# One transformer layer with a 64-expert FFN on one core: weight copies in fours, the first row loads on ScalarE's queue

## The chip, the cores and the metric

The kernel runs on one core of one Trainium2 chip. The time is the device time of one execution in microseconds; the median of three runs is given. The engines are TensorE (PE), VectorE (DVE), ScalarE (ACT), GpSimd (POOL) and SyncE (SP), which here only issues DMAs.

## What is computed

```
x = x + attn(bi_wkv(x, side, side, w, u, cond))      # 4 x 256 tokens, width 256
x = x + ffn(bi_wkv(x, side, side, w2, u2, cond))

def ffn(x):                                          # 1024 tokens as rows, 64 experts, top 8
    logits = x @ gate_weight.T
    probs = softmax(logits); routing_weights, selected = top_k(probs, 8), normalised
    for each expert e:
        gate, up = split(x @ gate_up_weights[e])     # 256 -> 2 x 96
        out = (silu(gate) * up) @ down_weights[e]    # 96 -> 256
        acc += combine[:, e] * out
```

All 1024 tokens are routed to 8 of 64 experts each. The change touches only how the FFN's operands reach the core.

## The kernel before

**Layout.** The kernel is written by hand: each engine has its own list of instructions and waits on semaphores. The attention runs in 16 rounds, and the routing of the six earlier blocks of 128 tokens is woven into it. What concerns the change begins at about 268 us.

**Scattering the rows.** Every token's row (256 values, its weight, its number: 1040 bytes) is scattered by GpSimd with indirect DMAs into `slot_rows` in HBM, where each expert has a range of its own. The last two blocks (`LAST`) are sent pick by pick, from pick 7 down to pick 0, and each pick j has a semaphore `last_sent[j]`. A token's picks are in falling order of the expert's number, so the experts' ranges become complete from the front: experts 0 and 1 (tile 0) can be read when `last_sent[0]` and `last_sent[1]` are in, experts 2 and 3 when the next two are, and so on.

**The expert loop.** The work is cut into 96 double tiles `d`, each of 2 x 64 rows of two experts (`SEQ` gives their order). Tiles 0 to 27 are the first rows of the experts 2d and 2d+1; tiles 28 to 91 are the further rows of whichever experts have more than 64, found by a table that VectorE makes at run time (`tile_table`, whose last step raises `rows_ready`); tiles 92 to 95 are those of the experts 56 to 63. Tiles 0 to 3 (`SINGLES`) are groups by themselves, after that a group is two tiles, so there are 50 groups. For each group TensorE turns the rows (`turn_rows`), VectorE copies them to `xg`, TensorE multiplies with gate and up (`gate_up`), ScalarE and VectorE form the activation, TensorE turns it (`turn_act`) and multiplies with down (`down`), ScalarE copies the result out and GpSimd scatters it to `pair_rows`. From group 4 on the steps of three groups are interleaved; groups 0 to 3 go one after another. VectorE does the steps of `tile_table` between the singles, and the last one in group 5 (`TABLE_AT`).

**The loads.** SP's list sets the order of the DMAs. `load_two(i)` copies the weights of experts 2i and 2i+1 (2 x 128 x 640 floats, 655 KB; called pair i here) into their place in `wts`; four experts, so two pairs, count on one semaphore `wts_ld[i // 2]`. 32 pairs are copied in all. How many may be copied early depends on what still lies in that memory: `free_projected` (10 pairs) once the projections are done, `free_scored` (13) once the scores are, four more after the attention's output, the rest between the row loads; pair 27 (`free_kept`) must also wait for `rows_ready`, as the table lies there. `load_rows(d, ...)` copies the rows of tile d with two DMAs into one of ten buffers `xrow`; from tile 10 on it waits until tile d-10 has been used (`act_ready`).

The copies of `x2tm` on ScalarE put the residual in order for the end of the kernel; TensorE makes their input and waits for all four of them before it turns tile 0.

Of the kernel before, what the change touches and what calls it, by code (L numbers as in the profile page):

```python
# [31 lines left out]
def adaln_attn_ffn(nc, x_t, side_t, cond, wu_t, wq_l, wk_l, wv_l, wq_t, wv_t, wgd_l, wo_l, gw_t, experts, out):  # L32
# [3 lines left out]
    NTB = NT // P  # L36
# [6 lines left out]
    EW = experts.shape[2]  # L43
# [3 lines left out]
    TOPK = 8  # L47
# [3 lines left out]
    CAP = NT  # L51
    HALF = NT // 2
    R = P // 2
# [4 lines left out]
    LOADS = 16  # L58
    PER = NE // LOADS
# [7 lines left out]
    slot_d = nc.dram_tensor("slot_rows", [NE * CAP, RW], F32, kind="Internal").ap()  # L67
    pair_d = nc.dram_tensor("pair_rows", [NPAIR, C], F32, kind="Internal").ap()

    with ExitStack() as ctx:  # L70
# [13 lines left out]
        o = 0  # L84
# [45 lines left out]
        w_off = o  # L130
# [4 lines left out]
        hf = at("hf", [P, 2, CC, T], take(4 * KIB))  # L135
        hh = at("hh", [P, 2, CC, T], take(4 * KIB), F32R)
        hl = at("hl", [P, 2, CC, T], take(4 * KIB), F32R)
        free_projected = (o - w_off) // (2 * EW * 4)
        k0 = take(8 * KIB)
        qoff = take(8 * KIB)  # L140
        free_scored = (o - w_off) // (2 * EW * 4)
        ek = at("ek", [P, CC, T], take(2 * KIB))
        ekv = at("ekv", [P, CC, T], take(2 * KIB))
        euk = at("euk", [P, CC, T], take(2 * KIB))
# [5 lines left out]
        v01 = take(16 * KIB)  # L150
        wo_sb = at("wo_sb", [P, H, C], take(16 * KIB))
        r2 = take(20 * KIB + 128)
        free_kept = (o - w_off) // (2 * EW * 4)
        r1 = take(16 * KIB)
        ei_row, ei_off = (at(n, [P, NE, NMORE], take(NE * NMORE * 4)) for n in ("ei_row", "ei_off"))
        assert o <= w_off + NE * EW * 4
        o = w_off + NE * EW * 4
# [53 lines left out]
        wts = at("wts", [P, NE * EW], w_off)  # L211
        x2tm = at("x2tm", [P, NTB, C], 8 * KIB)
        o = 16 * KIB
# [8 lines left out]
        o = spare  # L222
# [144 lines left out]
        def _(sp):  # L367
# [38 lines left out]
                    sp.dma_start(first_rows, zero[0:R].unsqueeze(1).to_broadcast([R, NE, RW])).then_inc(zeroed, 16)  # L406


            def load_two(i):
                sp.dma_start(wts[:, 2 * i * EW:2 * (i + 1) * EW].rearrange("p (e n) -> p e n", e=2),  # L410
                             experts[2 * i:2 * i + 2].rearrange("e p n -> p e n")).then_inc(wts_ld[2 * i // PER], 16)

            def load_rows(d, first):
                if d >= NROW:
# [3 lines left out]

            sp.wait_ge(proj_done, len(order))
            for i in range(free_projected):  # L420
                load_two(i)
            sp.wait_ge(scores, 3 * NU)
            for i in range(free_projected, free_scored):
                load_two(i)
            sp.wait_ge(h2_full, NB)
            sp.wait_ge(out_done, NB + TB)
            next_two = free_scored + 4
            for i in range(free_scored, next_two):
                load_two(i)
            for i in range(2):  # L430
                sp.wait_ge(sent[i], sent_ahead(LAST[i]))
            base_of = {}
            for d in range(NDBL):
                if d < SINGLES:
                    sp.wait_ge(last_sent[2 * d], 16 * len(LAST))
                    sp.wait_ge(last_sent[2 * d + 1], 16 * len(LAST))
                if d == 3:
                    sp.wait_ge(x2_turned, NTB // 2)
                j = SEQ[d]
                if j < FIXED:  # L440
                    load_rows(d, [slice((2 * j + h) * CAP, (2 * j + h) * CAP + R) for h in range(2)])
                else:
                    m = j - FIXED
                    if m == 0:
                        sp.wait_ge(rows_ready, 1)
                    if m % AHEAD == 0:
                        _, r16 = nc.values_load_multi_w_load_instructions(
                            t_rows[0:1, 2 * m:2 * (m + AHEAD)], engines=[SP_ENGINE], min_val=0, max_val=NE * CAP - R,
                            skip_runtime_bounds_check_because="each is 0 or an expert's base plus at most its row count less one tile")
                        for k in range(AHEAD):  # L450
                            base_of[m + k] = r16[2 * k:2 * k + 2]
                    load_rows(d, [bass.ds(r, R) for r in base_of[m]])
                if (d < SINGLES - 1 or d >= 2 * SINGLES) and next_two < FIXED:
                    if d >= 2 * SINGLES and next_two % 2 == 0:
                        sp.wait_ge(wts_ld[next_two // 2 - 2], wts_landing)
                    if next_two == free_kept:
                        sp.wait_ge(rows_ready, 1)
                    load_two(next_two)
                    next_two += 1
            sp.wait_ge(dn_done, group_of[LAST_EXTRA] + 1)  # L460
            for r in range(TOPK):
                last = NDBL - TOPK // 2 + r // 2
# [159 lines left out]
        def _(act):  # L622
# [68 lines left out]
            def load_table(func, i):  # L691
                nc.scalar.activation(scrap[:, i:i + 1], tf[:, 0:1], func)
# [121 lines left out]
            for t in LAST:  # L814
                fill_rows(t)
            load_table(ACT.Silu, 2)
            def copy_turned(a):
                n = len(GROUPS[a])
                act.wait_ge(at_done, a + 1)
                if a >= 1:  # L820
                    act.wait_ge(dn_done, a)
                copy(aT[0:I, 0:n, :], ps[0:I, 4, 0:n * P].rearrange("p (k t) -> p k t", k=n)).then_inc(at_copied, 1)
# [24 lines left out]
            def copy_down(g):  # L847
                for d in GROUPS[g]:
# [16 lines left out]
                        act.wait_ge(dn_done, group_of[FIRST_EXTRA + m - NCOPY] + 1)  # L865
                    copy(copy_dn[m % NCOPY][0:I], wts[0:I, bass.ds(dn_off[m] + CC * I2, C)]).then_inc(dn_copied, 1)

            for k in range(NTB // 2):
                act.wait_ge(x2_turned, k + 1)
                copy(x2tm[:, 2 * k:2 * k + 2, :], ps[:, 6 + k % 2, :].rearrange("p (t c) -> p t c", t=2)).then_inc(x2_copied, 1)  # L870

            for g in range(SINGLES):
                silu(g)
                copy_turned(g)
                copy_out(g)
# [897 lines left out]
```

## Time and profile before

| | |
|---|---|
| median of 3 runs | 538.07 us (533.5 to 541.74) |
| profiled execution | 538.07 us, span 536.3 us |
| TensorE busy | 462.9 us (86% of the span) |
| VectorE, ScalarE, GpSimd busy | 340.8, 311.2, 213.0 us |
| mean granted clock of TensorE | 0.94 of full speed |
| DMA | 79.49 MB, mean 148 GB/s |
| expert weights | 32 copies of 640 KB (of 1024 bytes) by SP |
| rows of tiles | 192 copies by SP, two for each tile |

A share of busy time is a mean over stages with different limits; the rows further down are of single stretches. "Idle before <- X" in a timeline is how long the engine stood still ahead of that instruction and what ended it. A DMA's issue on a queue (SPq) is not its transfer: the landing comes later and is given apart.

### The profile page before, as it was taken

The numbers are of one execution on the slowest core, as the hardware profiler recorded it, in microseconds if no ns is written. First come the engines' busy times: TensorE is split into PE (matmuls) and PEld (weight loads), VectorE is DVE, ScalarE is ACT, GpSimd is POOL, SyncE is SP. The second block draws the span as 40 slices with busy tenths as digits, with TensorE's granted clock in tenths as the row PEclk, the third lists the DMA queues.
The fourth block names the chain that finished last, engine by engine and source line by source line (L and its number), as shares of the span: only waits on it lengthen the run. The fifth ranks groups of instructions, "written<-read, shape, count | busy, mean of one in ns | idle before, by whom it ended". The sixth has DMA issues, their size and how long they took to land.

```text
span 536.3 us, 10226 instructions
## 1 busy us (share of the span) xinstructions
PE 462.9 (86%) x3049; PEld 340.8 (64%) x3049; DVE 340.8 (64%) x1108; ACT 311.2 (58%) x854; POOL 213.0 (40%) x224
## 2 busy tenths in 40 slices
PE   3887999999989799999989726876989999999675
PEld 1467767787778777878866612544767677776322
DVE  4968587588398489389589735522456666666143
ACT  4556786787676879777987701122355555555300
POOL 0344111014011571102578774124456665566600
PEclk9997999999999999999999765689999999999979
DMA  7930773000030220200299966899445554542297
GB/s 268 417 137 20 161 160 79 2 0 1 6 75 2 80 81 22 59 2 0 81 319 408 338 194 189 236 327 323 117 131 152 153 152 147 161 138 54 52 396 290
DMA packets 47318, 79.49 MB, mean 148 GB/s; under 512 B 8266, under 2 KB 31127, under 8 KB 46880
## 3 DMA queue, kind: packets, MB, share of 16 engines
q1 hardware_dynamic: 39584, 61.90, 37.9%
q0 software_dynamic: 7680, 16.93, 8.7%
q8 instruction: 26, 0.43, 0.3%
q14 instruction: 28, 0.23, 0.1%
HBM read 56.54 MB, written 26.44 MB: 155 GB/s over the span
## 4 chain that ended last, share of the span: by engine, by line
PE 50%; DVE 14%; ACT 14%; DMA 11%; issue 5%; SPq 3%; POOL 2%; DVEq 0%; POOLq 0%; ACTq 0%
PE ps L1668 11%; PE ps L1372 8%; PE ps L1497 6%; PE ps L1689 6%; ACT lg L687 4%; DMA wts<-in_experts_dram 3%; ACT lg L630 3%; DMA pairs<-pair_rows 3%; DVE lg L1013 3%; PE ps L1420 2%; PE ps L1368 2%; SPq L417 2%; PE ps L1370 2%; PE ps L1369 2%; POOL slot_rows L609 2%
## 5 line engine op out<-in xcount | busy, mean ns | idle before, releaser
L616 POOL DMA_INDIRECT pair_rows<-eout,dest x93 | 91.7, 986 | 78.8 <-ACT eout L630 48.0
L1668 PE MATMUL ps<-wts,xg 128*64 (+1 forms) x512 | 79.5, 363 | 6.8 <-DVE xg L1290 5.5
L687 ACT ACTIVATE lg<-lg,mneg 128x128 f32<-128x128 f32 (+1 forms) x128 | 56.4, 443 | 26.0 <-DVE mneg L1013 26.0
L1668 PEld LDWEIGHTS ps<-wts,xg 128*64 128x64 f32 x512 | 52.3, 150 | 24.4 <-issue 12.1
L1306 DVE SCALAR_TENSOR_TENSOR aact<-sact,xrow,ps 128x96 f32<-128x96 f32 x96 | 26.0, 310 | 61.0 <-ACT sact L829 59.0
L537 POOL DMA_INDIRECT slot_rows<-rows,pair_slot x48 | 48.9, 1020 | 34.6 <-issue 23.5
L829 ACT ACTIVATE sact<-ps 128x192 f32<-128x192 f32 (+1 forms) x50 | 16.2, 324 | 67.4 <-PE ps L1668 66.3
L1497 PE MATMUL ps<-oT,wo_sb 128*128 128x256 f32 x240 | 54.4, 380 | 0.0
L1689 PE MATMUL ps<-wts,aT 96*64 96x256 f32 (+1 forms) x256 | 52.3, 400 | 1.9 <-ACT aT L630 1.9
L1372 PE MATMUL ps<-ident,xrow 128*128 128x128 f32 x192 | 34.9, 302 | 16.9 <-DMA xrow<-slot_rows 16.9
L1290 DVE COPY xg<-ps 128x512 f32<-128x512 f32 (+1 forms) x50 | 33.0, 660 | 25.6 <-PE ps L1372 25.2
L1497 PEld LDWEIGHTS ps<-oT,wo_sb 128*128 128x128 f32 x240 | 44.6, 190 | 6.2 <-ACT oT L630 0.7
L1668 PE MATMUL ps<-copy_gu,xg 128*64 128x192 f32 x256 | 48.5, 332 | 0.0
L630 ACT ACTIVATE lg<-lg,rinv 128x128 f32<-128x128 f32 (+1 forms) x128 | 45.9, 449 | 0.8 <-DVE rinv L1021 0.8
L1372 PEld LDWEIGHTS ps<-ident,xrow 128*128 128x128 f32 x192 | 21.2, 147 | 38.4 <-issue 28.6
L630 ACT ACTIVATE eout<-ps 128x512 f32<-128x512 f32 (+1 forms) x47 | 27.9, 593 | 26.8 <-PE ps L1689 26.3
L1013 DVE CUSTOM_DVE_ANT_0 lg<-ps,bm 128x128 f32<-128x128 f32 (+1 forms) x128 | 36.9, 351 | 10.1 <-PE ps L1453 9.5
L1368 PE MATMUL ps<-hh,wqh 128*128 128x256 f32 x128 | 37.4, 292 | 1.6 <-DVE kl L972 1.6
L1369 PE MATMUL ps<-hl,wqh 128*128 128x256 f32 x128 | 36.2, 283 | 0.0
L1370 PE MATMUL ps<-hh,wql 128*128 128x256 f32 x128 | 36.2, 282 | 0.0
L497 POOL TENSOR_TENSOR eukv<-euk,vT 128x512 f32<-128x512 f32 x8 | 10.2, 1272 | 64.8 <-ACT euk L665 48.8
L503 POOL TENSOR_TENSOR df<-df,euk 128x512 f32<-128x512 f32 x7 | 9.0, 1281 | 67.3 <-DVE df L954 67.3
(234 smaller groups left out, 1179.0 us busy)
## 6 DMA issues: line engine op xcount, KB each, us to landing
wts<-in_experts_dram SPq DMA_DIRECT2D x32, 640.0 KB, 8.4
xrow<-slot_rows SPq DMA_DIRECT2D x192, 65.0 KB
pairs<-pair_rows SPq DMA_DIRECT2D x16, 512.0 KB, 11.1
slot_rows<-zero SPq DMA_DIRECT2D x1, 4160.0 KB, 24.0
wT<-in_wq_t_dram SPq DMA_DIRECT2D x4, 512.0 KB, 6.9
wq_raw<-in_wq_l_dram SPq DMA_DIRECT2D x1, 2048.0 KB, 15.2
wo_sb<-in_wo_l_dram SPq DMA_DIRECT2D x1, 2048.0 KB, 20.6
bm<-bias_rows SPq DMA_DIRECT2D x4, 512.0 KB, 3.5
```

The lines of the kernel that those rows point to most:

```text
L537: nc.gpsimd.indirect_dma_start(out=slot_d, out_offset=bass.IndirectOffsetOnAxis(ap=pair_slot[:, t, k:k + 1], axis=0), in_=r[:, k, :], in_o ...
L616: nc.gpsimd.indirect_dma_start(out=pair_d, out_offset=bass.IndirectOffsetOnAxis(ap=dest[:, d:d + 1], axis=0), in_=out_rows(d), in_offset=N ...
L630: copy = lambda o_, i_, s=1.0: nc.scalar.activation(o_, i_, ACT.Copy, scale=s)
L687: ins = nc.scalar.activation(t, t, ACT.Exp, bias=mneg[:, u % 2, c:c + 1], scale=-1.0, accum_out=rsum[:, u % 2, c:c + 1])
L1013: ins = V.tensor_tensor_reduce(t, s, m, 1.0, FLT_BIG, ALU.add, ALU.min, mneg[:, u % 2, c:c + 1])
L1368: nc.tensor.matmul(o_, a[0], b_[0], start=start, stop=False)
L1369: nc.tensor.matmul(o_, a[0], b_[1], start=False, stop=False)
L1370: return nc.tensor.matmul(o_, a[1], b_[0], start=False, stop=stop)
L1372: T_ = lambda o_, i_, n=P: nc.tensor.transpose(o_, i_, ident[0:n, 0:n])
L1497: ins = nc.tensor.matmul(ps[:, 7, m * T:(m + 1) * T], wo_sb[:, n * G + h, m * P:(m + 1) * P], oT[:, h, :], start=(n == 0 and m == 0 and h ...
L1668: ins = nc.tensor.matmul(ps[h * R:(h + 1) * R, 2 + u % 2, k * I2:(k + 1) * I2], xg[u % 2][:, k, cc, h * R:(h + 1) * R], moving, start=(cc ...
L1689: ins = nc.tensor.matmul(ps[h * R:(h + 1) * R, 6 + a % 2, k * C:(k + 1) * C], aT[0:I, k, h * R:(h + 1) * R], moving, start=True, stop=True)
```

## The change

Weights are now copied four experts at a time: `load_kept(i)` issues two copies of two experts, and all counts (`free_projected`, `free_scored`, `free_kept`) are in quads: 5, 6 and 13. After the attention's output SP issues two quads. Then it waits for the last scatters pick by pick and issues a quad after picks j = 1, 3 and 5. The rows of tiles 0 to 3 are no longer loaded by SP but by ScalarE (`load_first_rows`): tile 0's ahead of the four copies of `x2tm`, those of tiles 1 to 3 each ahead of that tile's `silu`. SP begins with tile 4 and issues a quad after every odd tile from 5 to 13; ahead of each it waits until the quad before it has landed, and ahead of quad 13 also for `rows_ready`.

```
-            def load_two(i):
-                sp.dma_start(wts[:, 2 * i * EW:2 * (i + 1) * EW].rearrange("p (e n) -> p e n", e=2),
-                             experts[2 * i:2 * i + 2].rearrange("e p n -> p e n")).then_inc(wts_ld[2 * i // PER], 16)
+            def load_kept(i):
+                for e in range(i * PER, (i + 1) * PER, 2):
+                    sp.dma_start(wts[:, e * EW:(e + 2) * EW].rearrange("p (e n) -> p e n", e=2),
+                                 experts[e:e + 2].rearrange("e p n -> p e n")).then_inc(wts_ld[i], 16)
...
             sp.wait_ge(out_done, NB + TB)
-            next_two = free_scored + 4
-            for i in range(free_scored, next_two):
-                load_two(i)
+            for i in range(free_scored, free_scored + 2):
+                load_kept(i)
+            next_kept = free_scored + 2
             for i in range(2):
                 sp.wait_ge(sent[i], sent_ahead(LAST[i]))
+            for k in range(TOPK):
+                sp.wait_ge(last_sent[k], 16 * len(LAST))
+                if k % 2 and k < TOPK - 1:
+                    load_kept(next_kept)
+                    next_kept += 1
+            sp.wait_ge(x2_turned, NTB // 2)
             base_of = {}
-            for d in range(NDBL):
-                if d < SINGLES:
-                    sp.wait_ge(last_sent[2 * d], 16 * len(LAST))
-                    sp.wait_ge(last_sent[2 * d + 1], 16 * len(LAST))
-                if d == 3:
-                    sp.wait_ge(x2_turned, NTB // 2)
+            for d in range(SINGLES, NDBL):
...
-                if (d < SINGLES - 1 or d >= 2 * SINGLES) and next_two < FIXED:
-                    if d >= 2 * SINGLES and next_two % 2 == 0:
-                        sp.wait_ge(wts_ld[next_two // 2 - 2], wts_landing)
-                    if next_two == free_kept:
+                if d % 2 == 1 and next_kept < LOADS:
+                    sp.wait_ge(wts_ld[next_kept - 1], wts_landing)
+                    if next_kept == free_kept:
                         sp.wait_ge(rows_ready, 1)
-                    load_two(next_two)
-                    next_two += 1
+                    load_kept(next_kept)
+                    next_kept += 1
...
+            def load_first_rows(d):
+                act.wait_ge(last_sent[2 * d], 16 * len(LAST))
+                act.wait_ge(last_sent[2 * d + 1], 16 * len(LAST))
+                for h in range(2):
+                    e = 2 * SEQ[d] + h
+                    nc.scalar.dma_start(xrow[d][h * R:(h + 1) * R], slot_d[e * CAP:e * CAP + R, :]).then_inc(rows_ld[d], 16)
...
+            load_first_rows(0)
             for k in range(NTB // 2):
...
             for g in range(SINGLES):
+                if g:
+                    load_first_rows(g)
                 silu(g)
```

On SP, the instructions around the last scatters, before (a tile's rows are `xrow`, with the buffer's number; `last_sent0` and its like are the scatters of the picks):

```order
L417 DMA xrow_167<-slot_rows 64x260 [waits last_sent0,last_sent1,sent1,sent0]
L417 DMA xrow_167<-slot_rows 64x260
L410 DMA wts<-in_experts_dram 128x2x640
L417 DMA xrow_168<-slot_rows 64x260 [waits last_sent3,last_sent2]
L417 DMA xrow_168<-slot_rows 64x260
L410 DMA wts<-in_experts_dram 128x2x640
L417 DMA xrow_169<-slot_rows 64x260 [waits last_sent5,last_sent4]
```

and now:

```order
L411 DMA wts<-in_experts_dram 128x2x640 [waits last_sent0,last_sent1,sent1,sent0]
L411 DMA wts<-in_experts_dram 128x2x640
L411 DMA wts<-in_experts_dram 128x2x640 [waits last_sent3,last_sent2]
L411 DMA wts<-in_experts_dram 128x2x640
L411 DMA wts<-in_experts_dram 128x2x640 [waits last_sent5,last_sent4]
L411 DMA wts<-in_experts_dram 128x2x640
L418 DMA xrow_171<-slot_rows 64x260 [waits x2_turned,last_sent7,last_sent6]
```

Two weight copies stand in the place of each tile's rows and its one copy. On SP a little later, from tile 8 to tile 11 (buffers 175, 176, 167, 168), now:

```order
L411 DMA wts<-in_experts_dram 128x2x640 [waits wts_ld11]
L411 DMA wts<-in_experts_dram 128x2x640
L418 DMA xrow_175<-slot_rows 64x260 x2
L418 DMA xrow_176<-slot_rows 64x260 x2
L411 DMA wts<-in_experts_dram 128x2x640 [waits rows_ready,wts_ld12]
L411 DMA wts<-in_experts_dram 128x2x640
L418 DMA xrow_167<-slot_rows 64x260 [waits act_ready]
L418 DMA xrow_167<-slot_rows 64x260
L418 DMA xrow_168<-slot_rows 64x260 [waits act_ready]
```

The wait for `rows_ready` stands ahead of the rows of tile 10; before, it stood behind those of tile 15. On ScalarE, from the copies of `x2tm` to tile 1, before:

```order
L630 ACTIVATE x2tm<-ps 128x512 [waits x2_turned] x4
L829 ACTIVATE sact<-ps 128x96 [waits gu_done]
L630 ACTIVATE aT<-ps 96x128 [waits at_done]
L630 ACTIVATE eout_first<-ps 128x256 [waits dest_ready,dn_done]
L829 ACTIVATE sact<-ps 128x96 [waits act_ready,gu_done]
```

and now:

```order
L823 DMA xrow_167<-slot_rows 64x260 [waits last_sent1,last_sent0]
L823 DMA xrow_167<-slot_rows 64x260
L631 ACTIVATE x2tm<-ps 128x512 [waits x2_turned] x4
L837 ACTIVATE sact<-ps 128x96 [waits gu_done]
L631 ACTIVATE aT<-ps 96x128 [waits at_done]
L631 ACTIVATE eout_first<-ps 128x256 [waits dest_ready,dn_done]
L823 DMA xrow_168<-slot_rows 64x260 [waits last_sent3,last_sent2]
L823 DMA xrow_168<-slot_rows 64x260
L837 ACTIVATE sact<-ps 128x96 [waits act_ready,gu_done]
```

The rows of tile 1 are now issued behind the copy of tile 0's output (`eout_first`), and likewise those of tiles 2 and 3 behind the outputs of tiles 1 and 2.

## Rows read from the trace of the kernel before

**Rows 1.** Chain of waits in order of time: start us, us, what.
```profile
324.96 5.64 DMA slot_rows<-rows,pair_slot
...
364.43 8.07 DMA xrow<-slot_rows
```
**Rows 2.** Busy times of three stretches: us, engines, TensorE's clock, DMA share, GB/s.
```profile
311.00:331.00 20.00, 8.21 (x32) 3.31 (x32) 7.77 (x13) 1.81 (x6) 13.73 (x14) 0.52 0.69 209
...
338.00:372.00 34.00, 25.70 (x188) 16.73 (x184) 12.41 (x42) 7.77 (x19) 9.49 (x10) 0.84 1.01 312
372.00:385.00 13.00, 12.46 (x106) 8.88 (x108) 5.40 (x18) 4.30 (x10) 5.30 (x7) 0.87 0.54 151
```
**Rows 3.** Timeline of SP's queue: start us, us, engine, line, operation.
```profile
319.54 1.23 SPq L417 DMA_DIRECT2D xrow<-slot_rows  x2
...
353.10 1.16 SPq L417 DMA_DIRECT2D xrow<-slot_rows  x2
```
**Rows 4.** Timeline of ACT, PE and DVE from the x2tm copies to rows_ready.
```profile
305.57 0.58 ACT L630 ACTIVATE x2tm<-ps 128x512 f32<-128x512 f32 x1
...
308.21 0.60 ACT L630 ACTIVATE x2tm<-ps 128x512 f32<-128x512 f32 x1 [0.26 <-PE ps L1372]
...
317.29 0.66 PE L1372 MATMUL ps<-ident,xrow 128*128 128x128 f32 x2 [9.12 <-DMA xrow<-slot_rows]
318.54 1.55 PE L1668 MATMUL ps<-wts,xg 128*64 128x192 f32 x8 [0.58 <-DVE xg L1290]
...
322.77 0.38 ACT L630 ACTIVATE eout_first<-ps 128x256 f32<-128x256 f32 x1 [1.22 <-PE ps L1689]
...
323.16 0.69 PE L1372 MATMUL ps<-ident,xrow 128*128 128x128 f32 x2 [0.44 <-DMA xrow<-slot_rows]
...
331.45 1.55 PE L1668 MATMUL ps<-wts,xg 128*64 128x192 f32 x8 [2.21 <-DVE xg L1290]
...
340.93 1.97 PE L1372 MATMUL ps<-ident,xrow 128*128 128x128 f32 x8
341.05 0.38 ACT L630 ACTIVATE eout<-ps 128x256 f32<-128x256 f32 x1 [1.22 <-PE ps L1689]
...
344.01 0.28 DVE L1277 CAST t_rows<-ps 128x128 int32<-128x128 f32 x1
```
**Rows 5.** Timeline of PE: turns of the rows of groups 8 to 12.
```profile
355.92 0.67 PE L1372 MATMUL ps<-ident,xrow 128*128 128x128 f32 x2 [1.84 <-DMA xrow<-slot_rows]
...
361.51 0.44 PE L1372 MATMUL ps<-ident,xrow 128*128 128x128 f32 x2 [0.63 <-DMA xrow<-slot_rows]
...
366.82 0.44 PE L1372 MATMUL ps<-ident,xrow 128*128 128x128 f32 x2 [1.97 <-DMA xrow<-slot_rows]
...
372.54 0.44 PE L1372 MATMUL ps<-ident,xrow 128*128 128x128 f32 x2 [2.38 <-DMA xrow<-slot_rows]
...
377.08 0.66 PE L1372 MATMUL ps<-ident,xrow 128*128 128x128 f32 x4
```
**Rows 6.** Chain of waits, two groups in a row of the later loop.
```profile
380.27 0.81 PE ps L1372 x6
...
383.39 0.81 PE ps L1372 x6
```
**Rows 7.** Weight copies from issue to landing: first two pairs, then pair 20 (338.7).
```profile
L410 SPq DMA_DIRECT2D wts<-in_experts_dram x2: 372/422/472, 268.5 to 268.9; - x2
DMA to landing us min/median/max: 4.0/4.8/5.6
...
L410 SPq DMA_DIRECT2D wts<-in_experts_dram x1: 586/586/586, 338.7 to 338.7; - x1
DMA to landing us min/median/max: 4.6/4.6/4.6
```
**Rows 8.** Scatters from issue to landing: two at 308 us, then those of 345 to 375 us.
```profile
DMA to landing us min/median/max: 2.4/2.6/2.8
...
DMA to landing us min/median/max: 6.5/6.9/7.3
```

## What I predict, and why

> **What bounds the kernel now.** I read the time around the chain of waits first, then the chain in order of time, then a table of busy times by stretch, and last the timelines of the engines between 305 and 385 us, since the diff touches nothing that runs outside them except which of the early expert weights are copied when. A "pair" below is one copy of the weights of two experts (655 KB), a "quad" two pairs that count on one semaphore, d a double tile of gathered rows, g a group of tiles.
>
> From 377 us on TensorE is the bound: a group takes 3.12 us, start to start [rows 6], and it goes on like that to the end of the expert loop. Groups 12 to 49 cannot be moved by this change otherwise than as a block: what counts is when group 12 starts, 377.08 us [rows 5]. Ahead of that three things take turns. From 311 to 331 us the core waits for the last scattered rows: the chain has a 5.64 us wait for the last scatter [rows 1], with the DMA engines 69% busy [rows 2]. From 317.3 to 341.4 us four single tiles go one after another through TensorE, VectorE and ScalarE, 5.86 us each (317.29 to 323.15, the end of the copy of its output) [rows 4]; the rows of the next tile are nearly always there before the tile ahead has finished. From 338 to 372 us the DMA engines are full (share 1.01) [rows 2] and the rows of a group queue behind the weights that SP issued ahead of them: the second halves of groups 8 to 11 start at 355.92, 361.51, 366.82 and 372.54 us [rows 5], 5.5 us apart, so 2.4 us more than TensorE needs; in the chain the last of these waits is 8.07 us of a row load [rows 1].
>
> **The change, part by part.** I carry one sum: the new start of group 12, less 377.08.
>
> *Rows 0 to 3 go from SP to ScalarE's queue.* The instruction order shows that load d=1 now stands behind the output copy of tile 0, d=2 behind that of tile 1, d=3 behind that of tile 2. The copy waits for the tile's last matmul. So a load that used to be in flight during the tile before it now starts only after it, and four tiles and three loads form one string. The nearest row for such a load is d=1 on SP: issue starts at 319.54, TensorE takes the rows at 323.16, so L = 3.62 us, with 1.23 us of it the two issues [rows 3, 4]. That is the lower bound for one load. The upper one comes from the full stretch: the rows of tile 15, issued from 353.10 us on behind a queue of weights, were taken at 361.51, 8.4 us later [rows 3, 5]; and a scatter needs 6.9 us from issue to landing there, against 2.6 us at 308 us [rows 8]. No row here shows a DMA issued by ScalarE; the two issues are taken at SP's 1.2 us. d=1 is issued at about 324 us into two quads, so I take 5.0; d=2 and d=3 meet one quad each and I take 4.0, near the lower end, as the row at 3.62 had a pair right behind it. Sum of the three: 13.0 us (10.9 to 25.2).
>
> The Trainium skill (DMA: Bandwidth & Descriptors, Queues, rings and completion order) says that each DMA engine goes round the queue rows that have work, a packet from each, and that SP and ScalarE have a row each. By it the loads on ScalarE's queue would not stand behind SP's weights and all three would cost about 3.6. The trace speaks against taking that whole: the scatters, on a queue of their own, were slowed from 2.6 to 6.9 us by the full engines [rows 8].
>
> Row 0 first: its load waits for the scatters of picks 7 and 6, as before, and starts at about 312 us. ScalarE now also holds the four copies of x2tm behind it; these ran from 305.57 to 308.81 before, 3.24 us [rows 4]; now they end at about 316.4, and TensorE, which waits for them, is ready for row 0 then. The rows arrived at 317.29, so the delay of the copies is hidden by 0.9 us and costs nothing. But SP, with no row load to issue first, sends a whole quad at the same moment. 0 to 4 us for the contention; I take 1.0.
>
> *Weights go in quads, earlier.* SP sends three quads (pairs 16 to 21) between the last scatters, where it sent three pairs (17 to 19). That is 2 MB more, some 6 us of the engines at 312 GB/s, in a stretch with about 6 us of idle DMA time (31% of 20 us) [rows 2]. The last scatter may land two or three us later than 330.6. It costs nothing: SP's rows 4 and up then start at about 333 instead of 332, and TensorE, held up by the singles, wants them only at 354.
>
> *New waits on SP.* Before, SP waited for the quad before the last, so two could be in flight; now each quad waits until the one ahead has landed, and behind it on SP stand the rows of the next two tiles. And the wait for rows_ready moves: it stood at tile 15, where the value had been there for 10 us (344.3 against 354.3); it now stands ahead of quad 13, at tile 9. rows_ready is written by VectorE in group 5 (344.29 us, 3.36 after TensorE starts the turns of group 4 at 340.93) [rows 4], so behind the singles. SP will have sent quads 11 and 12 by 342 and be through with tile 9 by 346; then it stands still, and the rows of tile 10 and all later ones with it, until the singles are done. Who waits: TensorE for group 7 (tiles 10, 11).
>
> The duration Q of one quad from issue to landing, alone: the first two pairs at 268 us landed at 268.9 + 5.6, so 6.0 after the first issue; a pair alone in this loop took 4.6, and a second one adds 2.0 (that same pair of copies) to 2.7 (the 5.45 us per two pairs of the full stretch) [rows 5, 7]. Q is 6.0 to 7.3; I take 6.6, as row loads and scatters run beside it.
>
> *The sum.* Row 0 at TensorE 317.3 + 1.0 = 318.3. Four tiles, 4 x 5.87 = 23.5, and 13.0 of loads: the copy of tile 3 ends at 354.8 (before 341.43, the last of [rows 4]'s copies with its 0.38). TensorE starts group 4 half a us before that, 354.3, as before, and rows_ready is there at 354.3 + 3.36 = 357.7. Then quads 13, 14 and 15, each issued when the one ahead has landed: 3 x 6.6 = 19.8, to 377.5. The rows of tiles 14 and 15 stand right behind quad 15 on the same queue and land about 0.4 later, so the second half of group 9 starts at 377.9. Before, the last such wait was at 372.54 in group 11, and group 12 started 4.54 later, one group at the low clock in between included (granted clock 0.87 of full speed from 372 to 385 us) [rows 2]; so group 10 starts at 382.4 and group 12, 6.24 later, at 388.7. After quad 15 no wait for weights is left, and SP issues two tiles of rows in some 2.5 us against 3.12 for a group. 388.7 - 377.08 = **11.6 us** later. As a formula: contention of row 0 + loads + 3Q - 22.2 = 1.0 + 13.0 + 19.8 - 22.2.
>
> What is hidden: VectorE's table steps, which held tile 2 back by 1.6 us before (TensorE waited 2.21 us for its xg, 0.58 for tile 0's) [rows 4], now fall into the waits for the loads; the string above is built from undisturbed tiles, so that is in it. Pair 12 goes out at 298 instead of 284 us and pair 16 at 312 instead of 298; both are used after 350. The end of the kernel, from the extra tiles on, keeps its length.
>
> The profiled execution took 538.07 us, with 536.3 of span, and is itself the median of the three. So 538.07 + 11.6 = **549.7 us**, 2.2% more. A measurement of this kernel tells from no change only what is over about 2%.
>
> **Rivals.**
>
> *The loads slip past the weights.* If ScalarE's queue gets its turns regardless of SP's weights, every load costs 3.62 and row 0 nothing: 0 + 10.9 + 19.8 - 22.2 = 8.5, or 546.6 us; with Q at 6.0 it is 6.7 and 544.8 us. For it: d=1 needed only 3.62 beside a pair. Against: the scatters' 6.9 us [rows 8], and the 5.64 us of the last one at 325 us [rows 1]. 40%, and it ends within 2%. (By the round of the queues that the Trainium skill describes on the page named above, this is the case that would come.)
>
> *The loads queue as the scatters did.* With 7.3 us for each load and 2 or more for row 0, the sum is 2 + 22 + 20.5 - 22.2 = 22.3, 560 us. For it: full DMA engines whenever a quad is in flight; against: between quad 12's landing (349) and rows_ready nothing is in flight but rows, and d=3 falls near there. 17%.
>
> *The weights were the bound, and they come earlier: faster.* At 331 us 12 pairs were left before and 10 are left now, and SP need not hold them until tile 8 (338 us). If the single tiles were over in time, quads 11 to 15 could run from 335.5 at the full stretch's 5.45 us and the last land at about 363, with group 12 some 8 us earlier: 530 us. The place where it decides is the string of singles: by the formula the change only gains if loads and 3Q together stay under 22.2, so with Q at 5.45 each load would have to take under 2.0 us, when the two issues alone take 1.2 and the shortest load seen 3.6. 3%.
>
> *The moved wait doesn't bind.* If rows_ready were there before SP comes to it, quads 13 to 15 would follow from 349 us on, and group 12 would start at about 381, +4, 542 us. It would need rows_ready 8 us ahead of my sum, and with loads at 3.62 it comes at 354.3 at the earliest, so it has no chance of its own; but it says what the place of that wait costs: 4 to 8 us.
>
> **How the numbers follow.** My own sum, loads of 4 to 6 us, has 40%; slipping past 40%; queueing 17%; faster 3%. The forecast is my sum, 549.7. It lies right at the 2% line (548.8), so of its 40% some 33 go to slower and 7 to no change; with 17 from queueing and 3 of the slipping case that makes 0.53 slower, 0.44 within 2%, 0.03 faster. Range: from 542 (the slipping case with Q at 6.0 and some spread of the runs, 533.5 to 541.7 before) to 560.
>
> **What the profile after will show.** ScalarE's row loads between the output copies of the singles; single tiles starting 9 to 11 us apart instead of 5.5 to 7; the last single's copy at about 355 (351 to 362); SP waiting 8 to 10 us for VectorE's t_rows just ahead of a weight copy; TensorE waiting for rows at groups 7, 8 and 9 some 6.6 us apart, and never again; a group time of 3.12 from there. I am wrong if a load issued by ScalarE takes much under 3.6 us from issue to use, if rows_ready comes before 350, or if group 7 does not wait.

## The result, and the profile after

The changed kernel took 555.13 us (median of 4, 553.62 to 557.92) against 536.81 us: the ratio is 1.037 (95% interval 1.029 to 1.045), 18 us slower. A second comparison, with other runs of both, gave 551.38 against 537.84 us, 1.026 (1.020 to 1.032). Against the 2% that the prediction took as the least that can be told from no change, the first is clear of it and the second just reaches across. The profiled execution took 550.61 us, 12.5 us more than that of the kernel before.

That profile was early by chance; the timed runs of the change took 553.6 to 557.9 us. The reason makes the rest readable. SP's first weight copy, ahead of which the change touches nothing, starts at 268.46 us before and at 267.19 after, and between 267.2 and 273.4 us in the twelve profiles of this study. So I count from that copy (**W**). At the other end, from the start of group 12 to the end of the span, all twelve show 159.1 to 159.5 us. What a version does between these two points is thus one number, from W to group 12: 108.6 us before, 122.2 after, **13.6 us** more. A second profile of the changed kernel gives 121.0. The number has a spread of its own: rows_ready comes 92.6, 90.2 and 89.5 us after W in three profiles (the change, its second profile, e5) whose string of singles has the same instructions, so a difference of 1 to 3 us between two profiles shows little. And the kernel before has one profile only.

In the chain of the changed kernel (start us, us, what), single tiles and their row loads take turns from 310 us on; then come weights and, last, the rows of group 9. These answer to [rows 1]:

```profile
311.41 7.30 DMA xrow<-slot_rows
...
324.89 7.82 DMA xrow<-slot_rows
...
338.81 3.69 DMA xrow<-slot_rows
...
360.29 5.68 DMA wts<-in_experts_dram
...
366.40 6.07 DMA wts<-in_experts_dram
...
373.94 5.87 DMA xrow<-slot_rows
```

The timeline of ScalarE, its queue (ACTq) and TensorE, as in [rows 4]:

```profile
310.83 1.19 ACTq L823 DMA_DIRECT2D xrow<-slot_rows  x2
...
314.73 0.60 ACT L631 ACTIVATE x2tm<-ps 128x512 f32<-128x512 f32 x1 [0.26 <-PE ps L1383]
...
318.84 0.66 PE L1383 MATMUL ps<-ident,xrow 128*128 128x128 f32 x2 [4.15 <-DMA xrow<-slot_rows]
...
324.31 0.38 ACT L631 ACTIVATE eout_first<-ps 128x256 f32<-128x256 f32 x1 [1.22 <-PE ps L1700]
324.38 1.23 ACTq L823 DMA_DIRECT2D xrow<-slot_rows  x2
...
332.75 0.69 PE L1383 MATMUL ps<-ident,xrow 128*128 128x128 f32 x2 [8.48 <-DMA xrow<-slot_rows]
...
338.31 1.12 ACTq L823 DMA_DIRECT2D xrow<-slot_rows  x2
...
342.63 0.66 PE L1383 MATMUL ps<-ident,xrow 128*128 128x128 f32 x2 [4.43 <-DMA xrow<-slot_rows]
...
348.16 1.12 ACTq L823 DMA_DIRECT2D xrow<-slot_rows  x2
...
351.10 0.66 PE L1383 MATMUL ps<-ident,xrow 128*128 128x128 f32 x2 [3.05 <-DMA xrow<-slot_rows]
...
356.44 1.97 PE L1383 MATMUL ps<-ident,xrow 128*128 128x128 f32 x8
356.56 0.38 ACT L631 ACTIVATE eout<-ps 128x256 f32<-128x256 f32 x1 [1.22 <-PE ps L1700]
...
359.52 0.27 DVE L1288 CAST t_rows<-ps 128x128 int32<-128x128 f32 x1
```

Each load is issued as the copy of the tile before begins, and TensorE stands still until it lands: 8.4 us for tile 1 (324.38 to 332.75), 4.3 for tile 2, 2.9 for tile 3. The singles end at 356.9 instead of 341.4 us. The bracket in the rows of tiles 1 to 3 was 0.44 or absent before.

SP's queue, to be read beside [rows 3], and what SP waited for (us in total, times, longest):

```profile
334.75 0.89 SPq L411 DMA_DIRECT2D wts<-in_experts_dram  x2
335.69 2.50 SPq L418 DMA_DIRECT2D xrow<-slot_rows  x4
341.38 0.92 SPq L411 DMA_DIRECT2D wts<-in_experts_dram  x2
342.35 2.41 SPq L418 DMA_DIRECT2D xrow<-slot_rows  x4
359.88 1.57 SPq L411 DMA_DIRECT2D wts<-in_experts_dram  x2
...
365.99 0.89 SPq L411 DMA_DIRECT2D wts<-in_experts_dram  x2
...
372.49 0.89 SPq L411 DMA_DIRECT2D wts<-in_experts_dram  x2
```

```profile
SPq L458 <- DVE t_rows L1288: 15.1, 1, 15.1
SPq L411 <- DMA wts<-in_experts_dram: 8.2, 3, 3.2
```

The hole from 344.8 to 359.9 us is the wait for rows_ready. TensorE then meets it as waits for rows, in groups 7, 8 and 9 (beside [rows 5]), and goes on with group 10 and, last, group 12:

```profile
366.53 0.81 PE L1383 MATMUL ps<-ident,xrow 128*128 128x128 f32 x4 [1.13 <-DMA xrow<-slot_rows]
...
373.16 0.97 PE L1383 MATMUL ps<-ident,xrow 128*128 128x128 f32 x4 [3.29 <-DMA xrow<-slot_rows]
...
379.95 0.77 PE L1383 MATMUL ps<-ident,xrow 128*128 128x128 f32 x4 [1.81 <-DMA xrow<-slot_rows]
...
383.18 0.66 PE L1383 MATMUL ps<-ident,xrow 128*128 128x128 f32 x4
...
389.42 0.66 PE L1383 MATMUL ps<-ident,xrow 128*128 128x128 f32 x4
```

The table of stretches (us, PE, PEld, DVE, ACT, POOL, clock, DMA share, GB/s), beside [rows 2]: more is moved while the scatters run, and then the DMA engines are partly idle (shares of 0.58 and 0.16), where they were full before.

```profile
311.00:331.00 20.00, 5.75 (x23) 3.07 (x23) 2.00 (x5) 3.19 (x7) 11.90 (x12) 0.50 0.88 288
...
338.00:355.00 17.00, 6.61 (x28) 2.72 (x26) 7.06 (x14) 1.54 (x5) 2.95 (x2) 0.50 0.58 185
355.00:362.00 7.00, 6.64 (x36) 4.62 (x35) 3.74 (x14) 0.95 (x3) 0.98 (x1) 0.55 0.16 32
362.00:384.00 22.00, 15.23 (x127) 9.77 (x124) 6.51 (x23) 5.26 (x13) 5.90 (x6) 0.92 0.82 272
```

### The profile page after: what moved, and what is told of

It reads as the page before. It is cut to its first block, busy times and chain, and to the rows that moved or that the text cites. A ratio compares the mean times of both kernels' runs of the same rounds, so it can differ in the third digit from the quotient of the medians.

```text
span 548.8 us, 10231 instructions
## 1 busy us (share of the span) xinstructions
PE 457.7 (83%) x3049; PEld 336.6 (61%) x3049; DVE 340.7 (62%) x1108; ACT 311.3 (57%) x854; POOL 212.4 (39%) x224
## 4 chain that ended last, share of the span: by engine, by line
PE 51%; DVE 15%; ACT 14%; DMA 12%; issue 5%; SPq 1%; POOL 1%; ACTq 0%; DVEq 0%; POOLq 0%
PE ps L1679 12%; PE ps L1383 9%; PE ps L1700 7%; PE ps L1508 6%; DMA xrow<-slot_rows 4%; ACT lg L688 4%; DVE lg L1024 3%; ACT lg L631 3%; DMA pairs<-pair_rows 3%; PE ps L1431 2%; DMA wts<-in_experts_dram 2%; PE ps L1379 2%; PE ps L1381 2%; PE ps L1380 2%; PE ps L1424 2%
## 5 line engine op out<-in xcount | busy, mean ns | idle before, releaser
L1679 PE MATMUL ps<-wts,xg 128*64 (+1 forms) x512 | 77.7, 354 | 5.2 <-DVE xg L1301 3.8
L1679 PEld LDWEIGHTS ps<-wts,xg 128*64 128x64 f32 x512 | 51.2, 145 | 22.0 <-issue 11.9
L1383 PEld LDWEIGHTS ps<-ident,xrow 128*128 128x128 f32 x192 | 21.2, 147 | 48.0 <-issue 38.2
```

What stands on the lines that cost most here:

```text
L1383: T_ = lambda o_, i_, n=P: nc.tensor.transpose(o_, i_, ident[0:n, 0:n])
L1679: ins = nc.tensor.matmul(ps[h * R:(h + 1) * R, 2 + u % 2, k * I2:(k + 1) * I2], xg[u % 2][:, k, cc, h * R:(h + 1) * R], moving, start=(cc ...
```

## The experiments

All against the kernel before, with its runs on the same chip. "W to 12" is read from one profile of each as above; the ratios are of timed runs.

| version | W to 12 | against before | ratio (95%) |
|---|---|---|---|
| before | 108.6 | | |
| the change | 122.2, again 121.0 | +13.6, +12.4 | 1.037 (1.029 to 1.045), again 1.026 (1.020 to 1.032) |
| e1 rows 0 to 3 on SP again | 109.9 | +1.3 | 1.006 (1.003 to 1.010) |
| e2 only ScalarE's loads | 117.0 | +8.4 | 1.020 (1.014 to 1.026) |
| e3 two quads in flight | 124.2 | +15.6 | 1.031 (1.026 to 1.036) |
| e4 ScalarE one tile ahead | 111.9 | +3.3 | 1.011 (1.007 to 1.016) |
| e5 rows_ready later | 115.3 | +6.7 | 1.022 (1.016 to 1.029) |
| e6 one quad in the scatters | 115.9 | +7.3 | 1.019 (1.013 to 1.025) |
| e7 e1, SP free | 107.2 | -1.4 | 1.000 (0.996 to 1.003) |
| e8 e7, rows first | 105.3 | -3.3 | 0.997 (0.994 to 1.000) |
| e10 e8, last quads later | 100.1 | -8.5 | 0.991 (0.988 to 0.994) |

Against the line of 2%, the change in its first comparison and e3 are slower; the second comparison, e2, e5 and e6 reach across the line; e1, e4, e7, e8 and e10 lie within it. The two columns do not quite agree: in all eleven comparisons the medians of the timed runs lie 0.6 to 4.7 us further to the slow side than the distance from W does (e10 gains 5.9 us by them, 531.94 against 537.84, and not 8.5). The 108.6 us of the kernel before may be long by a part of that, or the other versions may reach W later; no run tells the two apart.

**e1, the loads back on SP.** In the loop over the last scatters:

```
             for k in range(TOPK):
                 sp.wait_ge(last_sent[k], 16 * len(LAST))
+                if k == TOPK - 1:
+                    sp.wait_ge(x2_turned, NTB // 2)
+                if k % 2:
+                    load_rows(k // 2, [slice((k - 1 + h) * CAP, (k - 1 + h) * CAP + R) for h in range(2)])
                 if k % 2 and k < TOPK - 1:
                     load_kept(next_kept)
                     next_kept += 1
-            sp.wait_ge(x2_turned, NTB // 2)
...
-            load_first_rows(0)
...
-                if g:
-                    load_first_rows(g)
```

> The changed kernel, but the rows of tiles 0 to 3 are loaded by SP again, each ahead of the quad that follows its scatters. Quads, their early places and the waits on SP stay. Theory A (the string of single tiles and row loads carries most of the loss, as it also delays rows_ready, on which SP stands at tile 9): the singles end near 343 us instead of 356.9, rows_ready comes near 347 instead of 359.7, SP's wait for it shrinks from 15 us to under 3, group 12 starts near 380 to 382 instead of 389.4, and the time is 8 to 15 us under the changed kernel's, 1.005 to 1.01 of the kernel before. Theory B (quads in the scatter stage and one quad in flight carry most of it): group 12 stays at 386 or later and the time over 1.02 of the kernel before.

SP's wait for rows_ready and the start of group 12 in e1:

```profile
SPq L461 <- DVE t_rows L1288: 1.0, 1, 1.0
```

```profile
377.65 0.66 PE L1383 MATMUL ps<-ident,xrow 128*128 128x128 f32 x4
```

The singles ended at 341.9 us, rows_ready came at 344.8 and SP waited 1.0 us for it. Of the 13.6 us, 12.3 were gone; group 12 came earlier than the 380 to 382 expected. What is left, the quads with one in flight and their early places, cost 1.3 us from W and 3.1 by the timed runs (groups 6 to 9 are 6.7 to 7.1 us apart there, but the stage starts with one quad less to move). Theory A holds, theory B falls.

**e2, ScalarE's loads alone**, in the kernel before, with its pairs and waits.

> The kernel before with one part of the change: the rows of tiles 0 to 3 are loaded by ScalarE, at the places of the change. Pairs, their places and the waits on SP are those before. The singles then form the same string, with loads of 3.6 to 5 us, and end near 353 us; rows_ready comes near 356. SP reaches its wait for it only after tile 15, when the rows of tiles 4 to 15 and pairs 20 to 26 are out, so five pairs are left, some 14 us of full DMA engines, to 371 us. Theory A in its plain form (each us of the string is lost): 9 to 12 us over the kernel before. Theory C (the string alone is hidden, since the full DMA engines held the groups back until 372.5 anyway, and it costs only with rows_ready ahead of tile 10): group 12 between 378 and 382, 1 to 5 us over the kernel before.

It cost 8.4 us from W and 10.0 by the timed runs: more than theory C allowed, and about what A said. The loads of tiles 1 to 3 took 5.8, 3.3 and 7.5 us, not 3.6 to 5. SP did not wait for rows_ready here. What I had left out is the ring of ten buffers: tile d can only be loaded when tile d-10 has been used, so SP, having issued pair 24 at 345.5 us, stood at tile 13 until tile 3's activation was made, and went on at 355.5. SP's wait in this profile, and TensorE's turns of tile 3 and of groups 4 to 8:

```profile
SPq L417 <- DVE aact L1318: 19.9, 7, 9.6
```

```profile
352.03 0.66 PE L1384 MATMUL ps<-ident,xrow 128*128 128x128 f32 x2 [7.55 <-DMA xrow<-slot_rows]
357.37 1.97 PE L1384 MATMUL ps<-ident,xrow 128*128 128x128 f32 x8
362.63 0.66 PE L1384 MATMUL ps<-ident,xrow 128*128 128x128 f32 x4
366.38 0.66 PE L1384 MATMUL ps<-ident,xrow 128*128 128x128 f32 x4
369.50 0.66 PE L1384 MATMUL ps<-ident,xrow 128*128 128x128 f32 x4
```

The string ended 16.4 us later than before (15.4 counted from W); TensorE then reached group 7 9.0 us after group 4 and went on at 3.12 us a group up to group 10, without the waits for rows that the kernel before had. So 7 of the 15.4 us were given back, and theory C wanted 10 or more.

**e3, two quads in flight**: `wts_ld[next_kept - 2]` in place of `- 1`.

> The changed kernel with two quads in flight: each quad from 11 on waits for the quad before the last instead of for the last. The wait for rows_ready and ScalarE's loads stay. If one quad in flight is a large part of the loss, quads 13 to 15 take about 5.5 us each instead of 6.5 and the latency of one is saved as well: group 12 some 4 us earlier, at 385. If the stage is set by the singles and rows_ready and the quads then run at the rate of the DMA engines, 1 to 3 us earlier. Singles' loads can get slower, as two quads then stand beside them.

It won nothing; from W it was 2.0 us worse than the first profile of the change and 3.2 worse than the second, the time the same within the intervals. Quads 11 and 12 now flew together beside ScalarE's load of tile 2, which took 7.4 us (4.3 in the change), and SP merely reached its wait for rows_ready sooner and stood there for 21.2 us instead of 15.1. Behind rows_ready, from quad 13's issue (362.16) to the rows of group 9 (381.13), it took 19.0 us for the 20.1 of the change. A throttle taken away ahead of a later wait bought next to nothing.

**e4, ScalarE's loads one tile ahead**:

```
-                if g:
-                    load_first_rows(g)
+                if g + 1 < SINGLES:
+                    load_first_rows(g + 1)
                 silu(g)
```

> The changed kernel with ScalarE's row loads one tile earlier in its list: those of tile g+1 are issued ahead of tile g's silu, so they are in flight while tile g is computed. Same queue, same quads, same waits on SP. Theory A (the place behind the output copy makes the loss): single tiles some 6 us apart as before, singles over near 345 to 349, rows_ready near 350, group 12 near 381 to 384; 6 to 12 us under the changed kernel. If instead a load on ScalarE's queue is slow in itself beside quads (8.4 us measured for tile 1), the singles keep waiting and the gain stays under 4 us.

ScalarE's queue and TensorE at tiles 1 and 2:

```profile
322.69 1.14 ACTq L823 DMA_DIRECT2D xrow<-slot_rows  x2
```

```profile
330.79 0.69 PE L1383 MATMUL ps<-ident,xrow 128*128 128x128 f32 x2 [3.31 <-DMA xrow<-slot_rows]
336.17 0.69 PE L1383 MATMUL ps<-ident,xrow 128*128 128x128 f32 x2
```

10.3 of the 13.6 us were gone (9.1 against the second profile). Tile 1's load still took 8.1 us and TensorE still waited 3.3 for it; tiles 2 and 3 no longer waited for rows (they started at 336.17 and 343.19 us with no wait ahead). The queue and the quads are those of the change, so most of the loss comes from the place behind the output copy.

**e5, the wait for rows_ready behind tile 13**:

```
-                if d % 2 == 1 and next_kept < LOADS:
+                if d % 2 == 1 and next_kept < LOADS and (next_kept < free_kept or d > 11):
```

> The changed kernel, but quads 13, 14 and 15 are issued after tiles 13, 15 and 17 instead of 9, 11 and 13, so that the wait for rows_ready no longer stands ahead of the rows of tiles 10 to 13. ScalarE's loads and the single quad in flight stay. If the place of that wait is a term of its own, as the prediction has it (4 to 8 us), group 7 does not wait and group 12 starts near 384 instead of 389.4: 4 to 6 us under the changed kernel. If the quads themselves set the end (they still start only at rows_ready, near 360, and need 3 x 6.5 us), only which tiles stand behind them changes, from tile 15 to tile 19, two groups later in the loop: that alone is worth up to two groups, 6 us. The rival: the ring of ten row buffers holds tile 13 until tile 3 has been used (about 354), so that the rows come hardly earlier and less than 3 us are won.

6.9 us under the changed kernel, 5.7 under its second profile: the groups 6 to 10 ran without waiting, group 11 waited for rows behind quad 15. The last quad was issued 102.9 us after W against 105.3, which is 2.4 of it; the rest comes from which tile stands behind that quad, two groups further on. Not all of it is the edit's: the string, which the edit does not touch, was 3.1 us shorter here than in the first profile of the change and 0.7 shorter than in the second (rows_ready after W). That leaves 3.8 and 5.0 us for the place of the wait. The ring did hold SP, for 8.8 us in all, but not so long that a group waited.

**e6, one quad between the scatters**: `if k == 1:` in place of `if k % 2 and k < TOPK - 1:`.

> The changed kernel with only one quad (8) between the last scatters; quads 9 and 10 follow after tiles 5 and 7 and all later ones two tiles pairs later, quad 13 after tile 13. It is for the load of tile 1 on ScalarE, 8.4 us from issue to use in the changed kernel with quads 9 and 10 in flight. If those quads make its length, it falls to 3.5 to 5 us, and the loads of tiles 2 and 3, which then meet quads 9 to 11, become longer than their 4.3 and 2.9. If a load on ScalarE's queue is slow by itself at that point (for instance because of the scatters), it stays over 6.5. The last scatter should be in by 328 instead of 331.8. Time: the string a few us shorter, the quads two later; 2 us over to 5 us under the changed kernel.

The load of tile 1 fell from 8.4 to 3.0 us, below the range expected, and that of tile 3, now beside quads, rose from 2.9 to 6.3. ScalarE's queue and TensorE in e6:

```profile
328.77 1.13 ACTq L823 DMA_DIRECT2D xrow<-slot_rows  x2
```

```profile
331.80 0.69 PE L1383 MATMUL ps<-ident,xrow 128*128 128x128 f32 x2 [3.14 <-DMA xrow<-slot_rows]
```

The last scatters landed 2.7 to 2.8 us after their issue, and the last was in at 331.2 us, 59.5 after W, against 64.6 in the change and 61.9 to 62.9 in e3, e4, e5 and e9, which have the same quads there. So fewer bytes among the scatters bring them in 2.4 to 5 us earlier. They were still under way when tile 1's load took its 3.0 us, so it was the quads, and not the scatters, that made it long. But the string as a whole won nothing on the second profile of the change: rows_ready came 90.3 us after W here and 90.2 there. The 6.3 us (5.1 against the second profile) are those of e5, as the wait for rows_ready stands at tile 13 here too.

**e7 and e8, SP without the landing waits.** Both start from e1, without `sp.wait_ge(wts_ld[next_kept - 1], wts_landing)`; e8 issues quads 11 to 15 after tiles 9 to 17 instead of 5 to 13 (`d > 8` added to the condition).

> The kernel with the rows of tiles 0 to 3 back on SP and the early quads, now without SP's wait for the landing of the quad before. Only the waits for rows_ready and for the ring of row buffers are left on SP. With one quad in flight groups 6 to 9 started 6.5 to 7 us apart; at the rate of the full DMA engines it should be 5.5, the last quad landing near 362, and group 12 near 374 instead of 377.7: 3 to 4 us under the same kernel with one in flight, 0.5 to 1% under the kernel before. If latency between quads was already covered, no change.

> The same as the one with SP free of those waits, but quads 11 to 15 after tiles 9, 11, 13, 15 and 17 instead of 5 to 13. Theory: the groups before 12 wait since their rows stand behind weights on SP's queue, though no weight of quad 11 and up is used before tile 22. With the rows of tiles 4 to 9 ahead of all of them, groups 4 to 8 should not wait, the DMA engines stay full from 339 to about 366 us, and group 12 starts near 370: 5 to 8 us under the kernel before, ratio 0.985 to 0.99. Rival: the DMA engines' total is what bounds, and then group 12 stays at 374 to 377.

e7 gained 2.7 us on e1 and is level with the kernel before, not the 0.5 to 1% under it that was expected. e8 gained 2 more; groups 4 to 8 no longer waited, but groups 10 and 11 did, some 6 us apart, behind quads 14 and 15. Group 12 came 3.3 us earlier from W than before, not the 5 to 8 expected, and the ratio is 0.997.

**e9, the change again.**

> The changed kernel once more, unedited, for its size: its first profile gave 550.6 us, its timed runs 553.6 to 557.9. If that profile was early by chance (its first weight copy went out at 267.2 us, 1.3 us before the one of the kernel before and 2 to 4 us before most others), a second profile should show a first weight copy near 270, the same string of singles with loads of some 8, 4 and 3 us, group 12 some 122 us after the first weight copy and the last 159 us unchanged: 552 to 555 us. If the loads themselves differ from execution to execution, the distance of 122 us changes by several us.

W was 270.19, W to 12 121.0 us, the loads 6.9, 3.6 and 2.9 us. From W to group 12 the two profiles of the change differ by 1.2 us, and at W itself by 3.0: between these two, most of the spread lies ahead of W.

**e10, the last quads later still**: after tiles 9, 11, 13, 17 and 21.

```
-                if d % 2 == 1 and d > 8 and next_kept < LOADS:
+                if d in (9, 11, 13, 17, 21) and next_kept < LOADS:
```

> The version with the rows first and SP free of the waits for landings, with the last two quads later: quads 11 to 15 after tiles 9, 11, 13, 17 and 21. There, groups 10 and 11 still waited for rows that stood behind quads 14 and 15, and all weights are wanted only from tile 28 on. Theory: with these out of the way, groups 10 and 11 wait less, and group 12 starts 1 to 3 us earlier against the first weight copy: 103 us instead of 105.3 (108.6 in the kernel before), a ratio near 0.993. Rival: the last quad lands too late for tile 28 and a wait appears there, and nothing is won.

5.2 us less than e8 from W, more than expected. With 531.94 us and a ratio of 0.991 (0.988 to 0.994) it is the one version whose interval lies well under 1, though a gain of 0.9% is inside the 2% line. Its turns of the rows, groups 4 and 5 together, then 6 to 12:

```profile
348.29 1.97 PE L1382 MATMUL ps<-ident,xrow 128*128 128x128 f32 x8
352.18 0.66 PE L1382 MATMUL ps<-ident,xrow 128*128 128x128 f32 x4
355.93 0.66 PE L1382 MATMUL ps<-ident,xrow 128*128 128x128 f32 x4
359.06 0.66 PE L1382 MATMUL ps<-ident,xrow 128*128 128x128 f32 x4
363.26 0.71 PE L1382 MATMUL ps<-ident,xrow 128*128 128x128 f32 x4 [1.01 <-DMA xrow<-slot_rows]
366.44 0.66 PE L1382 MATMUL ps<-ident,xrow 128*128 128x128 f32 x4
369.88 0.41 PE L1382 MATMUL ps<-ident,xrow 128*128 128x128 f32 x2 [0.25 <-issue]
370.54 0.44 PE L1382 MATMUL ps<-ident,xrow 128*128 128x128 f32 x2 [0.25 <-DMA xrow<-slot_rows]
373.44 0.66 PE L1382 MATMUL ps<-ident,xrow 128*128 128x128 f32 x4
```

From group 4 to group 12 it needs 25.2 us, and eight times 3.12 is 25.0: the stage has become TensorE's.

## Why the prediction came out as it did

The direction and the order of events held: 549.7 us was predicted, 555.1 and 551.4 measured, inside 542 to 560. Several terms were mis-sized, and that the sum came within 2 us of the profile owes something to luck, as errors of 4.4 us to one side met 2.4 to the other. Step by step, against the sum of 11.6 us:

- **The string of singles** was there as described, and e1 and e4 show that it carries the loss. Its loads were mis-sized: 8.4 + 4.3 + 2.9 = 15.6 us (13.3 in the second profile) for 13.0, so 2.6 more. The first was taken at 5.0 and needed 8.4: this is the end of the range I took from tile 15's rows, and two quads were in flight, as I had noted. The lower bound of 3.62 was no bound: with the quads landed or nearly so, a load takes 2.8 to 3.0 us (tile 3 in the change, e3, e5 and e9, tile 2 in e5, tile 1 in e6). By its own criterion the prediction was wrong there. The singles started 13.9, 9.9 and 8.5 us apart, not 9 to 11.
- **Row 0** came 2.8 us later from W than before (2.7 in the second profile), for the 1.0 that I gave it: its load took 8.0 us from issue to use for the 5.3 before. The copies of x2tm ended at 315.3 us and stayed hidden, as said.
- **The tiles between** took 22.5 instead of 23.5 us, since a DMA on ScalarE's queue did not wait for the end of the copy ahead of it: it started at 324.38 us, and the copy ended at 324.69.
- **The wait for rows_ready** at tile 9 bound, 3.36 us after the turns of group 4, as before. It lasted 15.1 us, not 8 to 10: my own times (346 and 357.7) gave 12. The place of the wait was priced at 4 to 8 us; e5 gained 5.7 to 6.9 us, of which 3.8 to 5.0 are the place's.
- **Quads 13 to 15** took from 359.88 to the rows at 379.95, 20.1 us, for the 20.2 predicted (21.6 in the second profile).
- **The clock.** I carried over the group at the low clock from before (4.54 us to the next group). It was 3.23 us here. The granted clock was 0.62 to 0.64 of full speed from 372.5 to 377.1 us before, and 1.00 from 380.0 to 383.2 after. That gave 1.3 back.

2.6 + 1.8 - 1.0 - 0.1 - 1.3 = 2.0 us: with 11.6 that is the 13.6 measured from W. In the second profile the loads are only 0.3 over and the quads 1.4; row 0, the tiles between and the clock are off there as here.

**The rivals.** "The loads slip past the weights" fell in its strong form. The Trainium skill (DMA: Bandwidth & Descriptors, Queues, rings and completion order) has each DMA engine go round its queue rows. Here ScalarE's 130 KB took 8.4 us beside two quads on SP's queue and 3.0 us without them (e6), so a queue of its own did not keep a load from paying for the other queue's traffic; whether the engines took turns while it did, no run shows. "The loads queue as the scatters did" was true of tile 1 and of row 0. The faster rival fell at the singles, as the prediction had it. Its own case, though, is nearly e7: the singles over in time, and the DMA engines full from 339 to 364 us (share 1.00), with 3.4 us of SP's wait for rows_ready left. That won 1.4 us from W and nothing by the timed runs, not 8. e10 wins 8.5 us from W (5.9 by the timed runs) by another means, the last quads out of the way of the rows; that this is near the rival's 8 is chance. One mechanism was missing among my rivals: the ring of ten row buffers, hidden in the change behind rows_ready, and binding in e2 (9.6 us at tile 13).

Still open: the two comparisons of the change give 18 and 13.5 us. The profiles' 12.4 to 13.6 us fit the second. The first may hold a difference ahead of W, which lies anywhere within 6 us in the twelve profiles; that wasn't resolved, nor was the shift of 0.6 to 4.7 us between the timed runs and the distance from W.

## What to carry to other kernels

A load that is put into a computing engine's list starts when the waits ahead of it in that list allow; for a string of dependent tiles, put each load one tile ahead of its use in that list (e4). Before moving a wait in a DMA queue, list what stands behind it: in the change the rows of groups 7 to 9 stood behind quads 13 to 15, which are first wanted seven or eight groups later. Sending the urgent ones first and the patient ones last won 7.1 us (e10 against e7, from W), and the earlier starts of the quads no gain that the runs show (e1, e7). Where executions scatter at their beginning, measure from an event that the change cannot move to one behind which nothing differs, in more than one profile of each side, and set it beside the timed runs.

## What the runs showed of the hardware

- The same 130 KB of rows, two DMAs of 64 rows, took 2.8 to 8.4 us from the start of issue to use on ScalarE's queue: 6.9 to 8.4 for tile 1 with two quads in flight, 3.0 in e6 where they were not, 2.8 to 2.9 for tile 3, when the quads had landed or nearly so (the change, e3, e5, e9). The loads in flight are read from SP's list and the wait for each landing. The two issues took 1.1 to 1.2 us, as on SP.
- The last two scatters, GpSimd's, needed 7.0 to 7.8 us to land beside the quads of the change (5.6 to 6.4 in e3, e4, e5 and e9), 5.1 to 5.6 beside the pairs of the kernel before, and 2.7 to 2.8 in e6, with one quad. In the change:

```profile
DMA to landing us min/median/max: 7.0/7.4/7.8
```

- A DMA issue on ScalarE's queue began 0.07 us after the start of a 0.38 us copy that stands ahead of it in the list (324.38 and 324.31 us), so the end of that copy was not waited for.
- Full DMA engines did not by themselves set when group 12 starts. In e8 and in e10 the same copies are issued up to quad 13, and the engines are full from 352 to 370 us in both (share 1.06); with only the last two quads later among the rows, group 12 came 5.2 us earlier from W in e10.
